# K sums turned on VectorE and stored in 32 runs of 128 bytes; a broadcast load moved to a later step

### What is the reference?

```python
xn = layernorm(x)
q = elu(xn @ Wq) + 1; k = elu(xn @ Wk) + 1; v = xn @ Wv      # 16 heads of 64
k_sum = k.sum(axis=2)                                        # per batch and head
z = einsum('bhnd,bhd->bhn', q, k_sum)[..., None] + 1e-6
kv = einsum('bhnd,bhne->bhde', k, v)
x = x + (einsum('bhnd,bhde->bhne', q, kv) / z) @ Wo + bo
h = square(relu(layernorm(x) @ W_fc.T)); y = h @ W_proj.T
x = x + spikes(y) / 5        # 5 threshold steps of a leaky integrator
```

### What was edited?

The eight columns of sums (128 x 8) used to be copied, and then stored with one DMA that writes 1,024 runs of 4 bytes. Now VectorE turns the 32 columns that begin with them in 32x32 blocks, so that partition 32a + j holds 32 successive sums, and four DMAs store eight runs of 128 bytes each. The wait of the load goes to 64 accordingly. The broadcast load of the last batch's sums, first used at step 49, is issued in step 20 of the second stage and no longer in step 5.

```diff
-        kcol = sb("kcol", [P, B, PAIRS], F32)
+        krow = sb("krow", [P, B, 32], F32)
...
             def store_ks(b):
                 sp.wait_ge(ks_taken, b + 1)
-                sp.dma_start(ks_rows[b, :].rearrange("(j p) -> p j", p=P), kcol[:, b, :],
-                             allow_slow_non_contiguous=True).then_inc(ks_stored[b], 16)
+                blocks = ks_rows[b, :].rearrange("(j a r) -> a j r", a=4, r=32)
+                for a in range(4):
+                    sp.dma_start(blocks[a], krow[32 * a:32 * a + PAIRS, b, :]).then_inc(ks_stored[b], 16)
...
-                sp.wait_ge(ks_stored[b], 16)
+                sp.wait_ge(ks_stored[b], 64)
...
                 if t == 3:
                     store_ks(B - 1)
-                if t == 5:
+                if t == 20:
                     load_ks(B - 1)
...
                 dve.reciprocal(rk[:, b, :], acc[:, 3, 0:PAIRS]).then_inc(rk_ready, 1)
-                dve.tensor_copy(kcol[:, b, :], acc[:, 3, 0:PAIRS]).then_inc(ks_taken, 1)
+                dve.transpose(krow[:, b, :], acc[:, 3, 0:32]).then_inc(ks_taken, 1)
```

### Where does the old version spend its time?

One profiled execution on the slowest core, in us unless ns is written; L12 is line 12 of the kernel. 1 busy time (PEld: TensorE's weight loads), 2 busy tenths in 40 slices (PEclk: granted clock), 3 DMA queues, 4 the chain that ended last, 5 costly groups with the idle time before them and its releaser, 6 DMA issues.

```text
span 1097.6 us, 18724 instructions
## 1 busy us (share of the span) xinstructions
PE 1048.6 (96%) x6564; PEld 634.2 (58%) x6564; DVE 947.6 (86%) x1871; ACT 723.3 (66%) x1209; POOL 653.9 (60%) x390
## 2 busy tenths in 40 slices
PE   8999799989979998898999999999999999999997
PEld 4444244434434465555666766766666667667666
DVE  7888588858757679999999999999999999999966
ACT  6777577747757545577666766766667667667662
POOL 3444344434434444488787787787777777877742
PEclk9999899989989998999999999999999999999999
DMA  5445823452452237534444454454544444454421
GB/s 140 126 128 139 102 72 82 88 62 79 104 77 73 58 65 110 98 86 107 96 105 108 97 101 107 102 97 106 107 97 102 108 99 98 105 105 87 84 53 34
DMA packets 266990, 104.15 MB, mean 95 GB/s; under 512 B 221200, under 2 KB 264336, under 8 KB 266896
## 3 DMA queue, kind: packets, MB, share of 16 engines
q1 hardware_dynamic: 266896, 102.96, 45.0%
HBM read 33.69 MB, written 16.79 MB: 46 GB/s over the span
## 4 chain that ended last, share of the span: by engine, by line
PE 79%; DVE 12%; DMA 4%; ACT 2%; issue 1%; SPq 0%; POOL 0%; DVEq 0%; ACTq 0%; POOLq 0%
PE proj L433 26%; PE acc L554 14%; PE acc L532 14%; PE acc L519 12%; PE acc L459 12%; DMA xT<-xnat 4%; DVE feat L917 2%; DVE zsum L920 1%; DVE xn L775 1%; DVE feat L785 1%; DVE spikes L894 1%; DVE feat L818 1%; PE acc L478 1%; PE acc L470 1%; DVE xnat L780 1%
## 5 line engine op out<-in xcount | busy, mean ns | idle before, releaser
L1011 POOL TENSOR_TENSOR h<-h_f,h 128x512 f16<-128x512 f32 x128 | 145.9, 1161 | 156.9 <-ACT h L721 156.9
L433 PE MATMUL proj<-xn2T,xT 128*128 128x512 f16 x768 | 182.4, 389 | 23.0 <-DMA xT<-xnat 23.0
L1005 POOL TENSOR_TENSOR feat<-feat 128x1024 f16<-128x1024 f32 x64 | 190.6, 2978 | 11.7 <-ACT feat L699 11.7
L519 PE MATMUL acc<-m_all,qT 128*128 128x256 f16 x1536 | 180.6, 275 | 12.8 <-DMA qT<-feat 9.4
L554 PE MATMUL acc<-wpT,h 128*128 128x256 f16 x1536 | 177.8, 273 | 1.3 <-DVE spikes L894 1.3
L459 PE MATMUL acc<-feat,xnat 128*128 128x512 f16 x768 | 176.6, 380 | 1.5 <-DVE feat L818 1.5
L519 PEld LDWEIGHTS acc<-m_all,qT 128*128 128x128 f16 x1536 | 150.8, 99 | 45.7 <-DMA qT<-feat 11.3
L532 PE MATMUL acc<-xn2T,wfcT 128*128 128x512 f16 x768 | 176.2, 379 | 0.0
L433 PE MATMUL proj<-wq,xT 128*128 128x512 f16 x768 | 176.2, 379 | 0.0
L708 ACT ACTIVATE h_r<-acc 128x512 f32<-128x512 f32 x128 | 75.8, 596 | 147.0 <-PE acc L532 146.9
L554 PEld LDWEIGHTS acc<-wpT,h 128*128 128x128 f16 x1536 | 149.8, 98 | 21.1 <-DVE spikes L894 2.8
(11 more groups left out here) (62 smaller groups left out, 1477.4 us busy)
## 6 DMA issues: line engine op xcount, KB each, us to landing
x_t<-in_L_attn_x_dram SPq DMA_DIRECT2D x128, 128.0 KB, 2.3
xT_spill<-xT SPq DMA_DIRECT2D x64, 128.0 KB, 2.1
xT<-xT_spill SPq DMA_DIRECT2D x64, 128.0 KB, 2.3
out_dram<-out_t SPq DMA_DIRECT2D x64, 128.0 KB, 2.1
ks_all<-ks_rows SPq DMA_DIRECT2D x4, 512.0 KB, 4.3
m_all<-in_L_attn_Wk_dram SPq DMA_DIRECT2D x4, 256.0 KB, 4.5
xT<-xnat SPq DMA_TRANSPOSE x64, 2.4
m_all<-in_L_ffn_W_fc_dram SPq DMA_DIRECT2D x4, 256.0 KB, 3.5
```

The source lines that it names most:

```text
L433: mm = pe.matmul(proj[:, slot, half * HALF:(half + 1) * HALF], xT[:, u, left * C2 + c2, :], w[:, right, c2, half * HALF:(half + 1) * HALF] ...
L519: mm = pe.matmul(acc[:, 0, 0:D], qT[:, n % 4, left * PAIRS + j, :], m_at(n // BT, right, j), start=(i == 1), stop=(i == PAIRS * len(PRODUC ...
L1005: pool.tensor_tensor(feat16[:, n % 2, LO, :], feat[:, n % 2, :], feat16[:, n % 2, HI, :], ALU.subtract).then_inc(q_lo, 1)
L1011: pool.tensor_tensor(h[:, c % 2, LO, f, :], h_f[:, k % 4, :], h[:, c % 2, HI, f, :], ALU.subtract).then_inc(h_lo, 1)
```

### What were the times without the change?

| | |
|---|---|
| time, median of 3 runs | 1102.83 us (1101.97 to 1105.94) |
| the profiled execution: time, span | 1099.39 us, 1097.6 us |
| busy: PE, DVE, ACT, POOL | 96%, 86%, 66%, 60% |
| chain that ended last: PE, DVE, DMA | 79%, 12%, 4% |
| `ks_rows<-kcol`, 4 stores, 4.0 KB each, median from issue to landing | 12.2 us |
| `ks_all<-ks_rows`, 4 broadcast loads, 512 KB each, likewise | 4.3 us |
| `xT<-xnat`, 64 DMA transposes, likewise | 2.4 us |
| `qT<-feat`, 64 DMA transposes, likewise | 4.3 us |
| `PE proj L433 <- DMA xT<-xnat`, all waits | 23.0 us in 6 waits |

### Faster or slower?

Change in run time: -2.7%.

The changed kernel takes 1073.27 us (median of 4 runs, 1073.20 to 1074.04) beside 1103.74 us for the kernel before (median of 4 runs, 1101.97 to 1105.94): a ratio of 0.9725, 95% interval 0.9705 to 0.9744. The profiled execution took 1073.30 us, 26.1 us less than the profiled one of before (1099.39).

What follows compares the result with a forecast made beforehand. TensorE was taken to bound the first stage, up to about 370 us. From 1102.8 us, 26 us of stalls and slow batches came off and 3 us of remaining stall was added: 1080 us, range 1074 to 1090.

Steps and rivals of the forecast that it cites:

- Where it acts: First stage, three K-sum stores: TensorE stalls of 20.4 us and slow matmul batches of about 5.7, in all 26 us removed.
- What is left of the stalls: At each of the three first-stage stores about 1 us of stall stays, from three more issues of 0.58 us; 3 us in all.
- The starting point: Whole kernel: the sum starts from 1102.8 us, and 26 us of stalls and slow batches are subtracted from it.
- The mechanism: First-stage stores: 1,024 runs of 4 bytes land in 12.2 us and hold back the turn; the change cuts them to 32.
- The rival, that a store pays for its place between the turns: Landing time comes from the place, which all four stores keep; 5.2 us of added issues give 1108 us; no separate chance.
- The fourth store and the moved load: Fourth store's 4.89 us stall: gain of 0 to 2 us, VectorE being busy; moved load costs at most a microsecond or so.

### Why was the prediction right in its direction and wrong in its size?

**The main cause.** The kernel is 30.5 us faster by the medians, 26.1 us between the two profiled executions, because its stores of the K sums no longer write 1,024 runs of 4 bytes side by side (packed) into 4 KB of DRAM. Such a store landed in 12.2 us at the median and held up the transfers around it, the next tile's turn (its DMA transpose) among them, which took 10.2 to 11.6 us in place of 2.4; TensorE stood still for that turn, 6 to 8 us at each of three stores. Adding one such store per batch to the changed kernel, packed, brought the time back to 1097.97 us; the same 1,024 runs at 64 bytes from each other left it at 1072.80.

**Where it acts: right.** The forecast put the gain into the first stage, at the three stores there. Between the K sums of successive batches the three intervals shrank by 9.8, 9.8 and 8.0 us. Stalls and the slow batches of matmuls behind them account for 26.7 of these 27.6 us: 7.62 + 6.74 + 6.09 = 20.5 us of stall, and 2.0, 2.55 and 1.7 us in the batches. The second of these batches had lost more than the 2.0 us that the forecast had given it; after the stall of 6.74 us the granted clock was 0.50 of full speed from 223 to 230 us, the lower level of 1.2 GHz:

```profile
224.62 5.30 PE L433 MATMUL proj<-xn2T,xT 128*128 128x512 f16 x12 [6.74 <-DMA xT<-xnat]
```

```profile
223.00:230.00 7.00, 5.38 (x13) 1.90 (x14) 0.00 (x0) 0.04 (x1) 0.00 (x0) 0.50 0.44 81
```

**What is left of the stalls: mis-sized.** The forecast left 1 us of stall at each store, because it counted three more issues of 0.58 us, 1.7 us ahead of the turn. The four small issues at the first store took 1.53 us together, so the turn went out only 0.9 us later relative to the store; turns landed in 2.4 us again, and no stall was left at any of the three stores. That term was 3 us, and it measured 0.

**The starting point: mis-sized.** The forecast read the stalls in an execution of 1099.39 us and subtracted them from the median of 1102.83, 3.4 us higher. Had it left no residue, and started from the execution that the rows belong to, it would have come to 1099.39 - 26 = 1073.4 us. The kernel before took anywhere from 1096.5 to 1106.2 us in all its runs, while the changed kernel and four variants of it without a packed store (the load put back, or one more store of runs that stood apart) stayed between 1071.35 and 1074.67. That the spread of before comes from the packed stores' varying length is likely, since their landings varied from 11.6 to 14.1 us in one execution, but it was not traced run by run. The traces that there are put such differences into the first stage: in four different kernels with packed stores, profiled at 1096.07, 1099.39, 1100.80 and 1102.60 us, the last K sum came at 383.44, 386.64, 387.25 and 389.03 us, and what followed it took 710.9 to 711.8 us in each. These two terms, 3 and 3.4 us, make up nearly all of the 6.7 us from the forecast 1080 to the measured 1073.27.

**The mechanism: right in that the store held back the turn, wrong in what made it slow.** The forecast blamed the number of runs and argued that cutting them from 1,024 to 32 would help. The number alone was not the cause: 1,024 runs of 4 bytes landed in 3.6 us when they stood 512 bytes apart, in 3.8 at 64 bytes, in 3.0 when they went to SBUF, and in 11.8 when packed. Nor was the number enough to forecast a smaller store: with the old store cut into two of 512 runs, a first half still stalled TensorE by 5.2 to 7.0 us and the kernel took 1110.81. In the changed store each partition writes 128 bytes of its own, so that no two partitions write into the same 64 bytes any more; that agrees with these times, but sharing 64 bytes was not told apart from lying within 4 KB, and how a packed store comes to be slow stays open. In the Trainium skill, "DMA: Bandwidth & Descriptors", section Specifications, transfers want 512 bytes or more for full rate, and shorter ones are read, modified and written back. No run here shows what a short write does inside; that shortness by itself costs much is not borne out, since 4-byte runs that stood apart landed in 3.6 us.

**The rival, that a store pays for its place between the turns:** it fell. Four small stores now stand there at each batch, and no stall is left. With the old store issued by ScalarE on its own queue the kernel took 1102.19 us beside 1102.22, and the turns still landed in 10.5 to 12.5 us. So waiting in one queue is not what delays a turn. The Trainium skill says in "DMA: Bandwidth & Descriptors", section Issuing engines are not separate DMA queues, that DMAs of all issuing engines share the same 16 DMA engines and interleave; these two times agree. The store did not delay the turn by keeping those engines busy, as far as the trace counts it: with the store on ScalarE's queue its packets made up 2.9% of the engines' time from 116 to 133 us, and the turn still took 12.5 us.

**The fourth store and the moved load: right.** The forecast gave the stall of 4.89 us behind the fourth store, in the second stage, 0 to 2 us, since VectorE was busy there, and the moved load next to nothing. The stretch from the last K sum to the end is 711.0 us before, 711.7 after, and 711.0 with the load left in its old step (1072.77 us in all). The stall for the turn is gone, and TensorE's waits for VectorE there grew from 4.8 to 8.8 us.

### What carries over to other kernels?

A small store that writes single elements of neighbouring partitions side by side into DRAM is not paid for in bytes: look at its landing time and at what lands late while it is in flight, on any queue. Turn the data first, so that each partition writes a run of its own, or, where the layout is free, set the elements apart (64 bytes were enough here; what reading them back then costs was not tried). Cutting such a store in pieces, or issuing it from another engine, did not help here. When a gain is read from rows of one execution, subtract it from that execution's time and not from the median of others.

### What was not expected of the hardware?

- 1,024 writes of 4 bytes to DRAM landed in 3.8 us at 64 bytes from each other and in 11.8 us side by side, with the same number of packets in the whole kernel. Distances between 4 and 64 bytes were not tried.
- One packed store of 4 KB delays transfers of other queues: with it on ScalarE's queue, a DMA transpose of SyncE landed in 12.5 us where 2.4 is usual, and SyncE needed 8.69 us to issue another, while the store's own packets counted as 2.9% of the engines' time.
- Of two packed halves of the same size the one that writes the first 2 KB landed in 10.5 to 11.4 us, the one that writes the next 2 KB four tiles later in 7.4 to 8.9. The runs do not say why.
- Four DMAs from 8 partitions each were issued in 1.53 us together, 0.30 us each at the median; the one DMA from 128 partitions took 0.58.
